# The experts' first product with the weights stationary, in a two-layer attention and mixture-of-experts kernel

**Profile.** The page is one execution under the profiler, slowest core; times in us unless marked ns, Lnnn a source line. Parts: engine busy times, 40 slices in busy tenths (PEclk is TensorE's granted clock), DMA queues, the critical chain, the costliest instruction groups (busy, mean ns, idle before and its releaser), DMA issues. The chain is left out here.

```text
span 2278.1 us, 37556 instructions
## 1 busy us (share of the span) xinstructions
PE 2009.3 (88%) x12252; PEld 1551.9 (68%) x12253; DVE 1247.1 (55%) x2957; ACT 908.7 (40%) x1746; POOL 620.3 (27%) x571
## 2 busy tenths in 40 slices
PE   4788957999449999999999999999999974999994
PEld 2477944666237887887788887878788753666673
DVE  4273054666606676666676667767677654222223
ACT  2543412222215555454555555555555530322221
POOL 1300002333155323432343224432343001122220
PEclk9897958999659999999999999999999995999997
DMA  5501173111222122112221122112221119111113
GB/s 189 166 34 71 60 291 106 46 45 45 87 68 56 35 61 67 44 42 49 66 50 42 41 66 66 45 37 53 67 50 42 34 37 372 54 32 33 34 34 123
DMA packets 93660, 167.51 MB, mean 74 GB/s; under 512 B 22129, under 2 KB 54575, under 8 KB 91451
## 3 DMA queue, kind: packets, MB, share of 16 engines
q1 hardware_dynamic: 82875, 142.65, 21.8%
q0 software_dynamic: 8320, 20.65, 3.0%
q10 hardware_dynamic: 2304, 2.10, 0.3%
HBM read 79.90 MB, written 32.41 MB: 49 GB/s over the span
## 5 line engine op out<-in xcount | busy, mean ns | idle before, releaser
L1823 DVE TENSOR_REDUCE a_part_peak<-a_slot 128x1 f32<-128x512 f32 (+1 forms) x512 | 354.9, 731 | 312.1 <-PE a_slot L1648 311.4
L1785 ACT ACTIVATE a_probT<-a_slot 128x640 f32<-128x640 f32 x256 | 180.2, 704 | 476.0 <-PE a_slot L1657 258.1
L1648 PE MATMUL a_slot<-a_KHL,a_QHL 128*128 128x512 f32 (+1 forms) x1536 | 346.0, 361 | 19.5 <-DVE a_probT L1846 9.8
L1648 PEld LDWEIGHTS a_slot<-a_KHL,a_QHL 128*128 128x128 f32 x1536 | 273.5, 191 | 119.4 <-issue 52.4
L1773 ACT ACTIVATE a_prob<-a_slot,a_npeak 128x1024 f32<-128x1024 f32 x256 | 284.0, 1109 | 3.9 <-DVE a_npeak L1825 3.9
L1673 PE MATMUL a_po<-a_probT,a_V 128*64 128x256 f32 (+1 forms) x2304 | 277.0, 385 | 0.0
L1657 PE MATMUL a_slot<-ident,a_prob 128*128 128x128 f32 x2048 | 267.1, 274 | 0.0
L1657 PEld LDWEIGHTS a_slot<-ident,a_prob 128*128 128x128 f32 x2048 | 236.0, 143 | 8.5 <-issue 0.2
L1600 PE MATMUL a_side<-a_W,a_latT 128*128 128x128 f32 x1536 | 204.9, 286 | 24.9 <-DVE a_KT L1833 10.4
L1673 PEld LDWEIGHTS a_po<-a_probT,a_V 128*64 128x64 f32 (+1 forms) x2304 | 153.7, 136 | 87.3 <-issue 21.7
L1600 PEld LDWEIGHTS a_side<-a_W,a_latT 128*128 128x128 f32 x1536 | 191.1, 200 | 31.1 <-DVE a_KT L1833 15.0
(11 more groups left out here) (314 smaller groups left out, 3059.5 us busy)
## 6 DMA issues: line engine op xcount, KB each, us to landing
a_KHL<-a_KT SPq DMA_DIRECT2D x128, 256.0 KB, 4.5
a_QHL<-a_QT SPq DMA_DIRECT2D x128, 128.0 KB, 2.3
m_up<-_L_ffn_gate_up_proj_dram SPq DMA_DIRECT2D x8, 1024.0 KB, 9.5
m_up<-in_L_ffn_W_dram SPq DMA_DIRECT2D x8, 1024.0 KB, 8.6
m_down<-in_L_ffn_W_dram SPq DMA_DIRECT2D x8, 1024.0 KB, 14.1
a_prob_dram<-a0p_zeros SPq DMA_DIRECT2D x4, 1632.0 KB
a_dist_dram<-a_dist SPq DMA_DIRECT2D x4, 1632.0 KB, 8.1
a_band_prob<-a_prob_dram SPq DMA_DIRECT2D x4, 1632.0 KB, 6.7
```

The lines of the kernel that those rows point to most:

```text
L1648: ins = t_.matmul(out[:, lo:hi], q, KHL[:, pair.parity, h, part, lo:hi], start=part == 0, stop=part == 1)
L1785: a_.activation(probT[:, u // 4 % 2, HALF:KT_TILES, h, u % 2 * P:(u % 2 + 1) * P], slot[u % 2][:, HALF * P:KT_TILES * P].rearrange("p (t q ...
L1823: v.tensor_reduce(part[:, i:i + 1], slot[u % 2][:, lo:hi], AX.X, ALU.max).then_inc(part_peaked, 1)
```

**Timings so far.**

| | before |
|---|---|
| time, median of three | 2267.36 us |
| the profiled execution, its own time | 2280.04 us |
| its span | 2278.1 us |
| PE busy | 2009.3 us (88%) |
| PE weight load busy | 1551.9 us (68%) |
| DVE busy | 1247.1 us (55%) |
| ACT busy | 908.7 us (40%) |
| m0e_ph on PE, layer 0 | 142.7 us |
| m0e_py on PE, layer 0 | 75.6 us |
| m0e_paT on PE, layer 0 | 23.5 us |
| m1e_ph on PE, layer 1 | 142.8 us |
| m1e_py on PE, layer 1 | 141.3 us |
| m1e_paT on PE, layer 1 | 40.4 us |

**Reference program.**

```python
x = x + L0_xattn(layernorm(x), ctx, ctx, ...)          # 16 heads, 77 context keys
x = x + L0_ffn(layernorm(x), ...)                      # 8 experts, top 2
x = x + L1_xattn(ctx, layernorm(x), mask, ...)         # 16 heads of 64
x = x + L1_ffn(layernorm(x), ...)                      # 8 experts, top 2

# L0_ffn, of each token's two experts (hidden 256, 2*512 units):
gu = flat @ gate_up_proj[e] + gate_up_bias[e]
gate, up = minimum(gu[:, :512], 7), clip(gu[:, 512:], -7, 7)
down = ((up + 1) * gate * sigmoid(1.702 * gate)) @ down_proj[e] + down_bias[e]

# L1_ffn (hidden 256, 1024 units):
h = gelu(xe @ W1[e] + b1[e]); ye = h @ W2[e] + b2[e]
```

**Patch.** The first product is turned: the weights are the stationary operand and the turned tokens move, in tiles of 128 x 128, so that `ph` holds 128 units x 128 tokens eight times. The activation's result is then what the second product needs as its stationary operand; `paT`, the copy to `aT` and one step of the pipeline's depth go. ScalarE copies the block's expert weights (128 x 2048) into a two-deep buffer `w` first. The bias lies one value per unit and is broadcast along the tokens, so `bup` is 128 times smaller. `py` has two buffers. In the prelude the context loads are issued ahead of the clearing, and the experts' block is left without GpSimd's drain.

```diff
             def _(sp):
+                context.sync(sp)
                 sp.wait_ge(tails, 1)
                 sp.dma_start(rv[...], I["rel_v"]).then_inc(rv_loaded, 16)
                 sp.wait_ge(zeroed, 1)
                 for n in range(NN):
                     sp.dma_start(prob_d[n]..., zeros[:, :]).then_inc(cleared, 16)
-                context.sync(sp)
...
-        aT = sb("aT", [P, 2, FC, P])
+        w = sb("w", [P, 2, EC, UP])
-        py = ps("py", [P, BANK])
+        py = [ps(f"py{i}", [P, BANK]) for i in range(2)]
-        block = ctx.enter_context(nc.Block())
+        block = ctx.enter_context(nc.Block(no_gpsimd_drain=True))
...
                 if within(s):
-                    e = pe.value_load(...)
+                    pe.wait_ge(w_out, s + 1)
                     pe.wait_ge(xT_out, s + 1)
                     reached(pe, h_out, s - 1)
-                    for half in range(UP // BANK):
+                    for k in range(UP // P):
+                        cols = slice(k * P, (k + 1) * P)
                         for c in range(EC):
-                            cols = slice(half * BANK, (half + 1) * BANK)
-                            ins = nc.tensor.matmul(ph[:, q, cols], xT[:, c, :], up[:, bass.ds(e, 1), c, cols]..., ...)
+                            ins = nc.tensor.matmul(ph[:, q, cols], w[:, q, c, cols], xT[:, c, :], ...)
                     ins.then_inc(h_done, 1)
-                if within(s - 1):
-                    pe.wait_ge(a_done, s)
-                    reached(pe, aT_out, s - 1)
-                    for f in range(FC):
-                        ins = nc.tensor.transpose(paT[:, f, :], a[:, 1 - q, f * P:(f + 1) * P], ident[:, :])
-                    ins.then_inc(aT_done, 1)
                 if within(s + 1):
                     turn_x(s + 1, (r + 1) % GATHERS)
-                if within(s - 2):
+                if within(s - 1):
...
-                        ins = nc.tensor.matmul(py[:, 0:E], aT[:, q, f, :], ...)
+                        ins = nc.tensor.matmul(py[1 - q][:, 0:E], a[:, 1 - q, f * P:(f + 1) * P], ...)
...
+            def copy_w(b, q):
+                e = act.value_load(lists["expert"][0:1, bass.ds(b, 1)], min_val=0, max_val=NE - 1)
+                reached(act, h_done, b - 1)
+                nc.scalar.activation(w[:, q, :, :]..., up[:, bass.ds(e, 1), :, :]..., ACT.Copy).then_inc(w_out, 1)
+
             def body(s, r):
                 if isinstance(s, int) and s == 0:
                     copy_x(0)
-                if within(s - 1):
-                    ...
-                    nc.scalar.activation(aT[:, 1 - q, :, :], paT[:, 0:FC, :], ACT.Copy).then_inc(aT_out, 1)
+                    act.wait_ge(*up_ready)
+                    copy_w(0, 0)
                 if within(s + 1):
+                    copy_w(s + 1, 1 - q)
                     copy_x(s + 1)
...
-                    v.tensor_tensor(h[:, q, :], ph[:, q, :], bup[:, bass.ds(e, 1), :]..., ALU.add)
+                    v.tensor_tensor(h[:, q, :]..., ph[:, q, :]...,
+                                    bup[:, bass.ds(e, 1), :]....unsqueeze(2).to_broadcast([P, UP // P, P]), ALU.add)
...
-            bup, bdown = sb("bup", [P, NE, E * 4]), sb("bdown", [P, NE, E])
+            bup, bdown = sb("bup", [P, NE, 4 * E // P]), sb("bdown", [P, NE, E])
```

More of the change, by code:

```diff
@@ L991, in experts @@
         ph = ps("ph", [P, 2, UP])
-        paT = ps("paT", [P, max(FC, 4), P])
-        py = ps("py", [P, BANK])
+        py = [ps(f"py{i}", [P, BANK]) for i in range(2)]
         gathered = [sem(f"gathered{q}") for q in range(GATHERS)]
         scattered = sem("scattered")
-        xT_done, xT_out, h_done, h_out, a_done, aT_done, aT_out, y_done, y_out = (
-            sem(n) for n in ("xT_done", "xT_out", "h_done", "h_out", "a_done", "aT_done", "aT_out", "y_done", "y_out"))
+        xT_done, xT_out, w_out, h_done, h_out, a_done, y_done, y_out = (
+            sem(n) for n in ("xT_done", "xT_out", "w_out", "h_done", "h_out", "a_done", "y_done", "y_out"))
         step, gate_ready, sig_ready = sem("step"), sem("gate_ready"), sem("sig_ready")
         after = follow(ctx, h, a, ph)
-        block = ctx.enter_context(nc.Block())
+        block = ctx.enter_context(nc.Block(no_gpsimd_drain=True))
         def steps(engine, body):
@@ L1011, in steps @@
                     body(i * GATHERS + (begin + k), (begin + k) % GATHERS)
-            for s in range(end, BLOCKS + 2):
+            for s in range(end, BLOCKS + 1):
                 body(s, s % GATHERS)
@@ L1057, in body @@
                     turn_x(0, 0)
-                    pe.wait_ge(*up_ready)
-                if isinstance(s, int) and s == 2:
+                if isinstance(s, int) and s == 1:
                     pe.wait_ge(*down_ready)
                 if within(s):
-                    e = pe.value_load(lists["expert"][0:1, bass.ds(s, 1)], min_val=0, max_val=NE - 1)
+                    pe.wait_ge(w_out, s + 1)
                     pe.wait_ge(xT_out, s + 1)
                     reached(pe, h_out, s - 1)
-                    for half in range(UP // BANK):
+                    for k in range(UP // P):
+                        cols = slice(k * P, (k + 1) * P)
                         for c in range(EC):
-                            cols = slice(half * BANK, (half + 1) * BANK)
-                            ins = nc.tensor.matmul(ph[:, q, cols], xT[:, c, :],
-                                                   up[:, bass.ds(e, 1), c, cols].rearrange("p a n -> p (a n)"),
-                                                   start=c == 0, stop=c == EC - 1)
+                            ins = nc.tensor.matmul(ph[:, q, cols], w[:, q, c, cols], xT[:, c, :], start=c == 0, stop=c == EC - 1)
                     ins.then_inc(h_done, 1)
-                if within(s - 1):
-                    pe.wait_ge(a_done, s)
-                    reached(pe, aT_out, s - 1)
-                    for f in range(FC):
-                        ins = nc.tensor.transpose(paT[:, f, :], a[:, 1 - q, f * P:(f + 1) * P], ident[:, :])
-                    ins.then_inc(aT_done, 1)
                 if within(s + 1):
                     turn_x(s + 1, (r + 1) % GATHERS)
-                if within(s - 2):
-                    e = pe.value_load(lists["expert"][0:1, bass.ds(s - 2, 1)], min_val=0, max_val=NE - 1)
-                    pe.wait_ge(aT_out, s - 1)
+                if within(s - 1):
+                    e = pe.value_load(lists["expert"][0:1, bass.ds(s - 1, 1)], min_val=0, max_val=NE - 1)
+                    pe.wait_ge(a_done, s)
                     reached(pe, y_out, s - 2)
                     for f in range(FC):
-                        ins = nc.tensor.matmul(py[:, 0:E], aT[:, q, f, :],
+                        ins = nc.tensor.matmul(py[1 - q][:, 0:E], a[:, 1 - q, f * P:(f + 1) * P],
                                                down[:, bass.ds(e, 1), f, :].rearrange("p a n -> p (a n)"),
@@ L1098, in copy_x @@
                 nc.scalar.activation(xT[:, :, :], pxT[:, 0:E].rearrange("p (c n) -> p c n", c=EC), ACT.Copy).then_inc(xT_out, 1)
+            def copy_w(b, q):
+                e = act.value_load(lists["expert"][0:1, bass.ds(b, 1)], min_val=0, max_val=NE - 1)
+                reached(act, h_done, b - 1)
+                nc.scalar.activation(w[:, q, :, :].rearrange("p c n -> p (c n)"),
+                                     up[:, bass.ds(e, 1), :, :].rearrange("p a c n -> p (a c n)"), ACT.Copy).then_inc(w_out, 1)
             def body(s, r):
@@ L1103, in body @@
                     copy_x(0)
-                if within(s - 1):
-                    act.wait_ge(aT_done, s)
-                    reached(act, y_done, s - 2)
-                    nc.scalar.activation(aT[:, 1 - q, :, :], paT[:, 0:FC, :], ACT.Copy).then_inc(aT_out, 1)
+                    act.wait_ge(*up_ready)
+                    copy_w(0, 0)
                 if within(s + 1):
+                    copy_w(s + 1, 1 - q)
                     copy_x(s + 1)
@@ L1133, in body @@
                     dve.wait_ge(h_done, s + 1)
-                    reached(dve, a_done if layer == 0 else aT_done, s - 1)
-                    v.tensor_tensor(h[:, q, :], ph[:, q, :], bup[:, bass.ds(e, 1), :].rearrange("p a n -> p (a n)"),
+                    reached(dve, a_done if layer == 0 else y_done, s - 1)
+                    v.tensor_tensor(h[:, q, :].rearrange("p (k n) -> p k n", n=P), ph[:, q, :].rearrange("p (k n) -> p k n", n=P),
+                                    bup[:, bass.ds(e, 1), :].rearrange("p a k -> p (a k)").unsqueeze(2).to_broadcast([P, UP // P, P]),
                                     ALU.add).then_inc(h_out, 1)
@@ L1142, in body @@
                         dve.wait_ge(sig_ready, s + 1)
-                        reached(dve, aT_done, s - 1)
+                        reached(dve, y_done, s - 1)
                         v.tensor_tensor(a[:, q, :], h[:, q, 0:ff], sig[:, :], ALU.mult).then_inc(step, 1)
@@ L1146, in body @@
```

(12 more changed lines are left out.)

**After the run.** The kernel now needs 2.5% less time.

The changed kernel took 2210.24 us (median of four runs, 2208.21 to 2211.96), against 2265.71 us for the kernel before (median of four, 2263.99 to 2269.27): a ratio of 0.9753, 95% interval 0.9736 to 0.977, or 55.5 us less (by the interval 52 to 60 us). The profiled execution took 2211.17 us, its span is 2209.4 us.

The account below looks back on a forecast made before the run. TensorE was taken to set the pace in both mixtures. Gains of 34 + 17 (transposes), 7 (prelude), 4 (attention's start) and 1 (bias) sum to 63 us, so 2204 us, range 2188 to 2222 us.

Parts of the forecast that it names:

- the context loads: Layer 0's prelude: TensorE idles 10.12 us for the context; loaded first it comes in time, the clearing moves behind, 7 us gained.
- GpSimd's drain: Start of layer 1's attention: the drain is part of a 7.92 us gap; leaving it out gains 4 us.
- each removed transpose: Both layers' experts: 0.11 us each, on the path in full; 34 us in layer 1, 17 us in layer 0.
- The step that missed: Experts' first product: 32 instructions of 128 columns at 0.106 us make 3.40 us against 3.43 us, so its length stays.
- The strongest way to end slower: Experts' first product: weight loads show, 0.19 us per instruction, 2.7 us more a block, about 2415 us; chance of slower 0.03.
- ScalarE's copy: Experts' weights: an estimated 2.0 us a block, hidden in the steps except ahead of each mixture's first block, 2 x 2 us.
- the shorter pipeline: End of each mixture: gives back about as much as the unhidden first weight copies cost, 2 x 2 us.
- The smaller bias load: Start of the experts: relieves the first gathers, counted as 1 us.

**Why the prediction was right, and where it missed.**

The prediction was 2204 us, with 2188 to 2222 us as its range, and the kernel took 2210.24 us. It forecast 63 us less and 55.5 us came (52 to 60 us by the interval).

Main cause. The gain comes from the transposes of the activations, which are no longer needed when the first product puts the units on partitions. TensorE sets the pace of both layers' experts, so each removed transpose gives back its 0.11 us in full: with the transposes put back alone, and everything else of the change in place, the kernel took 2262.14 us, 51 us more than the changed one by the ratios, and the experts' stretches of layers 0 and 1 grew by 17.4 and 34.1 us. Forecast were 17 and 34 us.

The step that missed put a term at nothing: the prediction said that the first product, cut into 32 instructions of 128 columns, stays as long as it was. It took the pace of such instructions from a group of 16 in layer 1's attention, 0.106 us each from the start of the group (1208.51) to the start of the next line's (1210.21). The group's own length says more: 1.95 us, of which the last instruction takes 0.275 us (the median of one), leaves 1.675 us for 15 distances, 0.112 us each. By the prediction's reading only 0.025 us would lie between the starts of the 16th instruction and the next line's; why that start stands so early in the trace is not shown. 32 x 0.112 makes 3.57 us, and that is what the changed kernel shows, against 3.43 us before. In the kernel before, with only its pieces narrowed to 128 columns, the product took the same 3.57 us, the step grew from 7.98 to 8.12 us, and the whole kernel took 2275.66 us against 2267.71. Over 78 blocks it is 78 x 0.14 = 11 us, given back by the change: 51 - 11 = 40 us, and the experts' stretches shrank by 12.4 and 28.0 us. The 11 us are more than the 7.5 us by which the forecast was off, since leaving out the drain brought about 3 us more than was counted for it (below). The two errors partly cancel; with the first alone the forecast would have been about 2215 us, still in the range.

"TensorE: Matmul & The Clock Gate" of the Trainium skill, section "Back-to-back issue gap", gives the spacing of isolated matmuls at the full clock as the columns over 2.4 GHz plus 2.5 ns. If each instruction of a float32 product is counted with twice its columns, a count chosen here because it fits the wide ones, an estimate by it is 429 ns for 512 columns and 109 ns for 128. The traces agree for the wide one, 429 ns (3.43 us for eight); for the narrow one they show 112 ns, and the measured number decides.

The strongest way to end slower was that a weight load with every 128 columns would show in full, some 0.19 us an instruction and 2.7 us a block. It did not: a load takes 195 ns, but the loads overlap each other and the matmuls, and 32 pairs passed in 3.57 us. A small part may still be the load's. The loads of layer 1's first product are now busy 148.2 us, as long as its matmuls, where they were busy 59.9 us of 142.8 before, and transposes, also of 128 columns but with loads of 141 ns, follow each other at 0.109 us and not at 0.112. How the extra 0.14 us a block divide between narrower matmuls and more loads is open.

ScalarE's copy was forecast at 2.0 us and hidden; it took 1.89 us and was hidden in every steady step of both layers. Ahead of the first block it is open, as forecast at 2 us for each layer: 3.35 us from the first turned tokens to the first product in layer 1, against 1.25 us. That the shorter pipeline gives about as much back is borne out as a sum: with the transposes put back in the changed kernel the experts took 243.5 and 325.0 us, and in the kernel before with only its pieces narrowed 245.2 and 324.4 us, 1.1 us apart in all, so what else differs between the two evens out.

The context loads, issued ahead of the clearing of a DRAM buffer in layer 0's prelude: 7 us forecast, 7.4 us came; the block after the prelude starts at 54.99 instead of 62.37 us. The clearing now most likely ends last there, as the DMA engines are busy with it until about 53.8 us.

GpSimd's drain at the end of the experts' block: 4 us forecast. TensorE's gap ahead of layer 1's attention fell from 7.92 to 2.80 us, 5.1 us, and with the drain put back alone it was 7.90 us again. That kernel took 2220.92 us; its ratio of 0.9796 (0.9771 to 0.9822) against 0.9753 (0.9736 to 0.977) makes 10 us. Beyond the gap, its trace shows 2.8 us more from the attention's first product to its first scores (48.2 against 45.4 us), with TensorE still at 1.2 GHz where the changed kernel was already at 2.4 GHz. The prediction did not count this part. From before to after it was 1.8 us (47.2 to 45.4), and in all six traces the three with a gap of 7.9 us took 47.2 to 48.2 us there, the three with one of 2.8 us 45.2 to 45.4.

The smaller bias load was to relieve each layer's first gather of tokens, for 1 us in all. It did not: TensorE waited 10.16 us for the first gather in layer 1 and 9.80 us in layer 0, before 10.05 and 9.65 us, although 8.3 MB less were moved (159.24 against 167.51 MB).

With only the two side changes, the context loads issued first and the block without the drain, the kernel took 2257.05 us against 2267.71 us of before (ratio 0.9943, 0.9924 to 0.9963), which leaves about 43 us to the turned product. Not tried were the context loads alone, narrow pieces without more weight loads, and the first copy of the weights moved ahead of the gather.

**What to carry to other kernels.**

Ask of each transpose whether the product ahead of it could have written its result turned, by swapping which operand stands still; where TensorE sets the pace, their time comes back in full (0.11 us each here), and the swap costs the narrower instructions (4 ns in 112 here) and, in this kernel, a copy of the weights of 1.89 us a block that another engine hides. Read the pace of an instruction from the length of a row with many of them, less the last one's duration, and hold a reading by the start of the next line's row against it: here the two agreed for the first product ahead of a transpose and differed by 5% in the group that the prediction used. And a gap at the end of a block can cost more than its length, as TensorE's clock rose later behind the longer gap here (1.8 to 2.8 us more).

**What the runs showed of the hardware.**

A weight load of 195 ns did not hold back a stream with one matmul every 112 ns: consecutive loads overlap, so that 1248 of them are busy 148.2 us, 0.119 us each. The narrow instruction took 4 ns more than a quarter of the wide one's 429 ns; how much of that is its load's was not separated.

A float32 product's instruction of 128 columns took 112 ns and of 512 columns 429 ns (3.43 us for eight): four narrow ones cost 17 ns more than the wide one, and the narrow ones took the same whichever operand stood still.

After an idle time of 7.90 us (the drain put back) TensorE's clock stayed at 1.2 GHz from the attention's first product at 609.42 past 621.00, with TensorE at work for most of that time. After one of 2.80 us (the changed kernel) it was at 2.4 GHz by the second group of 16, 4.35 us after the first product at 605.76. The length of the gap does not settle it alone: in the kernel before, after 7.92 us, the first two groups of 16 took 3.75 and 3.71 us but the group of 8 at 647.16, 8.8 us after the first product, took 1.10 us, where with the drain put back it took 1.99 us. What decides was not tried.

Two executions of kernels that are alike in layer 0's attention can differ by 8 us there: 278.6 us in the profiled execution of before, 275.0 us with the side changes alone, and 269.8 to 270.9 us in the other four. A comparison of spans would have put this down to the change.
